# A cross-attention and expert kernel: keys and queries transposed by DMA instead of on TensorE

**Profiler page.** How to read it: one execution, slowest core, us unless ns; L and a number is a source line. 1 busy time by engine, 2 the same in 40 slices (tenths; PEclk the granted TensorE clock), 3 DMA queues, 4 the chain that set the end, 5 groups by cost and what they waited for, 6 DMA issues and landing times.

```text
span 305.4 us, 6443 instructions
## 1 busy us (share of the span) xinstructions
PE 261.7 (86%) x2202; PEld 161.5 (53%) x2202; DVE 266.1 (87%) x664; ACT 210.6 (69%) x426; POOL 208.2 (68%) x252
## 2 busy tenths in 40 slices
PE   0578889999998999773669999999999999999992
PEld 0357777777777777662323434444444444444440
DVE  5678888889999998879599999989998999989990
ACT  3478889999998999862688986645555465655641
POOL 2977889999998999875627876555554545454551
PEclk9999999999999999999999999999999999999998
DMA  3559500000000000000000000001000010001001
GB/s 76 164 155 298 145 3 1 3 2 2 0 2 4 2 0 2 2 4 0 0 0 4 0 0 2 0 0 36 2 0 0 0 36 0 0 3 34 0 3 34
DMA packets 10448, 7.81 MB, mean 26 GB/s; under 512 B 1664, under 2 KB 9904, under 8 KB 10416
## 3 DMA queue, kind: packets, MB, share of 16 engines
q1 hardware_dynamic: 9840, 7.39, 8.5%
q10 hardware_dynamic: 576, 0.01, 0.1%
HBM read 6.35 MB, written 1.05 MB: 24 GB/s over the span
## 4 chain that ended last, share of the span: by engine, by line
PE 57%; DVE 28%; issue 8%; POOL 4%; DMA 1%; ACT 1%; POOLq 0%; DVEq 0%
PE bank L956 11%; PE bank L958 10%; PE bank L957 10%; PE bank L840 5%; DVE mx L569 5%; PE bank L829 4%; PE bank L861 4%; PE bank L979 3%; DVE bank L796 3%; DVE x1s L596 3%; PE bank L850 3%; DVE gated L800 3%; PE bank L876 2%; DVE att L588 2%; PE bank L877 2%
## 5 line engine op out<-in xcount | busy, mean ns | idle before, releaser
L362 POOL TENSOR_TENSOR hidl<-hid,hidh 128x512 f16<-128x512 f32 x64 | 74.1, 1158 | 65.7 <-ACT hidh L490 65.7
L306 POOL TENSOR_TENSOR probl<-prob,probh 128x512 f16<-128x512 f32 x64 | 75.5, 1182 | 1.9 <-ACT prob L408 1.9
L504 ACT ACTIVATE silu<-bank,b1a 128x512 f32<-128x512 f32 x64 | 43.7, 683 | 40.3 <-PE bank L958 40.2
L796 DVE TENSOR_SCALAR bank<-bank,b1b 128x512 f32<-128x512 f32 x64 | 48.3, 754 | 6.0 <-PE bank L958 3.7
L956 PE MATMUL bank<-xh,w1h 128*128 128x512 f16 x128 | 49.0, 382 | 3.1 <-DVE hid L805 2.5
L408 ACT ACTIVATE probh<-bank 128x512 f16<-128x512 f32 x64 | 38.1, 595 | 17.2 <-PE bank L861 17.2
L957 PE MATMUL bank<-xh,w1l 128*128 128x512 f16 x128 | 48.8, 381 | 0.0
L958 PE MATMUL bank<-xl,w1h 128*128 128x512 f16 x128 | 48.8, 381 | 0.0
L490 ACT ACTIVATE hidh<-hid 128x512 f16<-128x512 f32 x64 | 40.2, 629 | 12.1 <-DVE hid L805 11.3
L805 DVE SCALAR_TENSOR_TENSOR hid<-bank,gated 128x512 f32<-128x512 f32 x64 | 44.2, 691 | 2.2
L840 PE MATMUL bank<-kqT 27*128 27x128 f16 x256 | 35.4, 305 | 11.8 <-DVE mx L569 10.7
(11 more groups left out here) (124 smaller groups left out, 541.4 us busy)
## 6 DMA issues: line engine op xcount, KB each, us to landing
call<-in_ctx_dram SPq DMA_DIRECT2D x16, 128.0 KB, 2.2
w1f<-in_L_ffn_w_dram SPq DMA_DIRECT2D x1, 2048.0 KB, 9.6
xall<-in_x_dram SPq DMA_DIRECT2D x16, 64.0 KB, 2.1
out_dram<-outb SPq DMA_DIRECT2D x4, 256.0 KB, 2.3
b2r<-in_L_ffn_b_dram SPq DMA_DIRECT2D x2, 8.0 KB, 3.0
len_i<-in_itok_Bx_dram ACTq DMA_DIRECT2D x1, 8.0 KB, 3.0
kb<-in_L_xattn_b_dram ACTq DMA_DIRECT2D x1, 0.5 KB, 3.1
gx<-in_g_xattn_dram ACTq DMA_DIRECT2D x1, 0.5 KB, 4.0
```

What stands on the lines that cost most here:

```text
L306: nc.gpsimd.tensor_tensor(probl[par][:, i, :, :], prob[par][:, i, :, :], probh[par][:, i, :, :], ALU.subtract).then_inc(lo_ready, 1)
L362: nc.gpsimd.tensor_tensor(hidl[e % HID_SLOTS][:, :], hid[e % 2][:, :], hidh[e % HID_SLOTS][:, :], ALU.subtract).then_inc(hidl_ready, 1)
L796: nc.vector.tensor_scalar(p_hb[par][:, :], p_hb[par][:, :], b1b[:, e:e + 1], W_SCALE * (1.0 - LIMIT), ALU.add, ALU.max).then_inc(lin_ready, 1)
```

**Starting point.**

| | before |
|---|---|
| median of 3 runs | 307.22 us (307.19 to 307.27) |
| time of the profiled execution | 307.19 us |
| span of the profiled execution | 305.4 us |
| PE busy | 261.7 us (86%) |
| DVE busy | 266.1 us (87%) |
| ACT busy | 210.6 us (69%) |
| POOL busy | 208.2 us (68%) |
| 60 to 75 us, of 15 us: PE, DVE, ACT, POOL busy | 13.81, 13.46, 13.58, 13.98 us |
| `front_T`, L829 on PE, keys and queries, 128 matmuls | 9.7 + 10.1 us |
| `evacuate_front`, L402 on ACT, 16 copies | 16.2 us, 1013 ns each |
| granted TensorE clock | 0.995 of full speed |

**Computes.**

```python
Q, Kh, Vh = heads(layernorm(x)) * dh**-0.5, heads(k_mem), heads(v_mem)
logits = einsum('bhqd,bhkd->bhqk', Q, Kh) + b + MASK_VALUE * (1 - valid)
x = x + tanh(g_xattn) * merge(softmax(logits) @ Vh)
xn = rmsnorm(layernorm(x)) * norm_scale
gates = softmax of the 4 largest of (xn @ wg + bg), spread over the 16 experts
h = xn @ w1 + b1                      # per expert, even and odd columns a and b
y = (min(a, 7) * sigmoid(1.702 * a) * (clip(b, -7, 7) + 1)) @ w2 + b2
out = x + tanh(g_ffn) * (x + sum over experts of gates * y)
```

**Patch.** SyncE issues two DMA transposes per batch, from `kst` and `qst` straight to `kqT`, 128 x 512 f16 each. The eight TensorE transposes, their PSUM bank and the ACT copy are gone. `kqT` has three buffers in place of two. What waited for the copy now waits for the DMAs, and `keys_hi` waits for the transposes that read the buffer before. SyncE issues the loads of later batches between the transposes, and the expert weights (3 MB) after the transposes of batch 6.

```diff
+KQT_SLOTS = 3
-        kqT = ring("kqT", [S, 2, NB, S], F16)
+        kqT = ring("kqT", [S, 2, NB, S], F16, KQT_SLOTS)
...
+        def wait_kqT(eng, b):
+            eng.wait_ge(kqT_in[b % 2], 32 * (b // 2 + 1))
...
-            for t in range(1, B // 2):
-                for par in range(2):
-                    sp.wait_ge(ctx_in[par], 16 * t)
-                    sp.wait_ge(x_in[par], 16 * t)
-                    load(2 * t + par, par)
-            sp.dma_start(w1f[:, :].rearrange("p (e n) -> p e n", e=E), w1.rearrange("e h n -> h e n")).then_inc(w1_in, 16)
-            sp.dma_start(w2f[:, :].rearrange("p (e n) -> p e n", e=E), w2.rearrange("e h n -> h e n")).then_inc(w2_in, 16)
+            def load_next(b):
+                if b < B:
+                    sp.wait_ge(ctx_in[b % 2], 16 * (b // 2))
+                    sp.wait_ge(x_in[b % 2], 16 * (b // 2))
+                    load(b, b % 2)
...
+            def front_T(b):
+                if b >= 2:
+                    wait_kqT(sp, b - 2)
+                if b >= KQT_SLOTS:
+                    sp.wait_ge(exp_done, NB * (b - KQT_SLOTS) + NB)
+                for a, (side, ready) in enumerate(((kst, k_ready), (qst, q_ready))):
+                    sp.wait_ge(ready, b + 1)
+                    sp.dma_start_transpose(kqT[b % KQT_SLOTS][:, a, :, :],
+                                           side[b % 2][:, :, :].rearrange("p h r -> p (h r)")).then_inc(kqT_in[b % 2], 16)
+
+            for b in range(2, 4):
+                load_next(b)
+            for b in range(B):
+                front_T(b)
+                if b == 6:
+                    load_weights()
+                load_next(2 * b + 4)
+                load_next(2 * b + 5)
...
                 act.wait_ge(ctx_in[par], 16 * (half + 1))
+                if not early(b, 2):
+                    wait_kqT(act, b - 2)
...
-            def evacuate_front(b, par):
-                act.wait_ge(kqT_done, b + 1)
-                nc.scalar.activation(kqT[par][:, :, :, :].rearrange("p a j s -> p (a j s)"), p_kqT, ACT.Copy).then_inc(kqT_ready, 1)
...
                 dve.wait_ge(max_read, NB * b + NB)
-                dve.wait_ge(kqT_done, b + 1)
+                wait_kqT(dve, b)
...
-            def front_T(b, par):
-                pe.wait_ge(k_ready, b + 1)
-                pe.wait_ge(q_ready, b + 1)
-                if not early(b, 1):
-                    pe.wait_ge(kqT_ready, b)
-                for a, side in enumerate((kst, qst)):
-                    flat = side[par][:, :, :].rearrange("p h r -> p (h r)")
-                    for j in range(NB):
-                        c = (a * NB + j) * S
-                        last = nc.tensor.transpose(p_kqT[:, c:c + S], flat[:, j * 128:(j + 1) * 128], idh[:, :])
-                last.then_inc(kqT_done, 1)
-
             def logits(b, par, i):
                 if i == 0:
-                    pe.wait_ge(kqT_ready, b + 1)
+                    wait_kqT(pe, b)
...
-                if exists(2):
-                    front_T(b + 2, par)
```

More of the change, by code:

```diff
@@ L156, in flamingo_block @@
         p_max, p_exp = bank[0:2], bank[2:4]
-        p_kqT = bank[4][:, :].bitcast(F16)
         p_q2T = bank[5][:, :].bitcast(F16)
@@ L178, in flamingo_block @@
             "st1_ready mv1_ready var1_ready rs1_ready qf_ready qhi_ready q_ready khi_ready k_ready vhi_ready v_ready")
-        kqT_done, kqT_ready, mhi_ready, q2_ready, q2T_done, q2T_ready = sems(
-            "kqT_done kqT_ready mhi_ready q2_ready q2T_done q2T_ready")
+        kqT_in, mhi_ready, q2_ready, q2T_done, q2T_ready = sems(
+            "kqT_in0 mhi_ready q2_ready q2T_done q2T_ready")
+        kqT_in = (kqT_in, sem("kqT_in1"))
         max_done, max_read, exp_done, prob_ready = sems("max_done max_read exp_done prob_ready")
@@ L253, in _, with load_weights @@
                 sp.dma_start(dst, src).then_inc(s, 16)
-            for t in range(1, B // 2):
-                for par in range(2):
-                    sp.wait_ge(ctx_in[par], 16 * t)
-                    sp.wait_ge(x_in[par], 16 * t)
-                    load(2 * t + par, par)
-            sp.dma_start(w1f[:, :].rearrange("p (e n) -> p e n", e=E), w1.rearrange("e h n -> h e n")).then_inc(w1_in, 16)
-            sp.dma_start(w2f[:, :].rearrange("p (e n) -> p e n", e=E), w2.rearrange("e h n -> h e n")).then_inc(w2_in, 16)
+            def load_next(b):
[3 more added lines that the diff above has]
+                    load(b, b % 2)
+            def load_weights():
+                sp.dma_start(w1f[:, :].rearrange("p (e n) -> p e n", e=E), w1.rearrange("e h n -> h e n")).then_inc(w1_in, 16)
+                sp.dma_start(w2f[:, :].rearrange("p (e n) -> p e n", e=E), w2.rearrange("e h n -> h e n")).then_inc(w2_in, 16)
+            def front_T(b):
[15 more added lines that the diff above has]
+                load_next(2 * b + 5)
             for n in range(G):
@@ L447, in _ @@
             nc.scalar.activation(tg[:, :], gx[:, :], ACT.Tanh).then_inc(tanh_ready, 1)
-            for b in range(2):
-                evacuate_front(b, b)
             act.wait_ge(ns_in, 16)
@@ L477, in step @@
                         expert_hi(e)
-                if exists(2):
-                    evacuate_front(b + 2, par)
             run_batches(act, step)
@@ L839, in logits @@
                 for j in range(NB):
-                    last = nc.tensor.matmul(p_max[i % 2][:, j * S:(j + 1) * S], kqT[par][r, 1, j, :], kqT[par][r, 0, j, :],
+                    last = nc.tensor.matmul(p_max[i % 2][:, j * S:(j + 1) * S], kqT[b % KQT_SLOTS][r, 1, j, :], kqT[b % KQT_SLOTS][r, 0, j, :],
                                             start=True, stop=True)
@@ L860, in shifted_logits @@
                 for j in range(NB):
-                    last = nc.tensor.matmul(p_exp[i % 2][:, j * S:(j + 1) * S], kqT[par][r, 0, j, :], q2T[par][r, j, :],
+                    last = nc.tensor.matmul(p_exp[i % 2][:, j * S:(j + 1) * S], kqT[b % KQT_SLOTS][r, 0, j, :], q2T[par][r, j, :],
                                             start=True, stop=True)
@@ L901, in _ @@
             pe.wait_ge(id_ready, 2)
[L902 to L906, removed]
+            for i in range(NB):
                 logits(0, 0, i)
```

**After the run.**

| | before | after |
|---|---|---|
| median | 307.25 us (307.19 to 307.3) | 313.16 us (313.12 to 313.52) |
| span of the profiled execution | 305.4 us | 311.3 us |
| PE, ACT busy | 261.7, 210.6 us | 248.1, 195.9 us |

What follows compares the result with a forecast made beforehand. The prediction took the attention step as a loop between DVE and PE, all four engines about nine tenths busy. It summed 307.2 - 0.7 + 3.1 + 1.9 = 311.5 us, range 305.5 to 328.

Steps and rivals of the forecast that it cites:

- a loss of 3.1 us in the middle steps: Middle batches: the queries' transpose comes 0.44 us late, half counted, 0.22 us a step, 3.1 us over 14 steps.
- The gain of 0.7 us: Attention stage: without the eight transposes PE gains about 0.05 us a step, 0.7 us over 14 steps.
- the start: Batch 0: queries ready at about 8.2 us, used at 10.43; nothing hides a 4.1 us transpose, so 1.9 us lost.
- this collision: Expert weights, queued ahead of batch 7's transposes, may add a microsecond or two; not counted in the sum.
- the latency: A queries' transpose, queued behind the keys', guessed at 4.1 us, between a plain load's 2.2 us and twice as much.
- The slack of 3.66 us: Middle batch: query rows ready at 58.08 us, first product reads their transpose at 61.74, leaving 3.66 us.
- The way to a faster kernel: Transposes landing in 2.2 us like a load lose nothing anywhere; about 306 us; chance of a faster kernel 0.22.
- a transpose of 6 us: The same sum with each transpose taking 6 us in place of 4.1 gives 326 us.
- the eight TensorE transposes were hidden: Attention stage: transposes end at 52.05 us, shift rows PE needs next at 51.98, so what is removed is mostly hidden.

**Why the sum came out near, from terms that did not.**

The kernel went from 307.25 to 313.16 us. The forecast was 311.5 us, in a range from 305.5 to 328, slower. The direction was right and the time lies in the range, but that the sum came within 1.7 us is luck: its largest term, a loss of 3.1 us in the middle steps, did not occur, and the largest loss measured, 3.6 us behind the weights, stood outside the sum. The gain of 0.7 us did not occur either, and the start came out near in part by causes that were not in its term.

**The main cause: 3.6 of the 5.9 us come from one transfer.** The expert weights, 3 MB, are issued right behind the transposes of batch 6. Those of batch 7 are issued 5 us later and land only when the weights are through; TensorE stands still for 4.05 us, and that one step takes 11.3 us in place of 7.7. With the same bytes in eight pieces between the transposes of batches 6 to 13 the kernel took 309.59 us, 3.57 less. The order in one queue is not all of it: with the weights issued from ScalarE's queue, 1.3 us before the transposes of batch 6, the kernel took 316.61 us, and those transposes landed 8.1 and 11.5 us after their issue in place of 2.4. The first product to read them came 14.2 us after the weights' issue, beside 14.3 us when they shared a queue. What is shared is the DMA engines, whose share of busy time stood at 0.99 to 1.15 from 52 to 62 us there, and at 1.04 to 1.10 from 56 to 64 us in the changed kernel. In the Trainium skill, DMA: Bandwidth & Descriptors, section Issuing engines are not separate DMA queues, says that DMAs of all issuing engines run on the same 16 DMA engines and interleave; the run with two queues agrees, as the transposes' packets ran among the weights' from 55 us on. The prediction named this collision and gave it "a microsecond or two", outside its sum: right in kind, too small by about half.

**The start: 2.3 us, forecast 1.9.** Nothing hides the latency for batch 0, as forecast. It splits in three. 0.4 us lie ahead of any transposing: the second input load ends a wait of 0.38 us which the profile of the kernel before does not have; it may be a difference between executions, and why is open. 1.0 us is the path from ready keys to the first product, 4.0 us by DMA against 2.9 by TensorE and ACT. The other 0.9 us come right after, where the shift rows of batch 0 take 1.63 us in place of 0.45; they end 0.06 us after a select of GpSimd's ends, in the kernel before the first of two, here the second. So of the 1.9 us that were to come from the transposes' latency 1.0 came, and that the total is near is luck. With batches 0 and 1 back on TensorE and the weights in pieces the kernel took 307.48 us, ratio 1.0 (0.999 to 1.001), so that the start and the weights are all there is.

**The middle steps: forecast a loss of 3.1 us, measured none.** The step that failed is the latency. I put a transpose at 4.1 us, between a plain load and twice that. It lands 2.4 to 2.5 us after its issue by the median, as a load of 128 KB does, and since the key transpose is issued 1.3 us earlier the queries' does not stand behind it. The slack of 3.66 us that I had read was right; from batch 5 on the transpose leaves 1.2 us of it unused as a rule, and 0.2 and 0.1 us in batches 10 and 13, where it came later. The way to a faster kernel that I had named, a transpose as fast as a load and about 306 us, thus had the latency nearly right (2.4 us, not 2.2), and fails by the weights and by the start, where the issue of the key transpose holds SyncE for 1.29 us and the queries' waits. (For a transpose of 6 us my sum comes to 326.7 us, not 326; nothing hangs on it.)

**The gain: forecast 0.7 us, measured none.** That the eight TensorE transposes were hidden was right, and it is the reason why 13.6 us of PE time and 14.7 us of ACT time bought nothing. PE's next work waits for the shift rows on DVE, which need the last maxima; the transposes filled that wait. In a middle step the wait was 0.25 us with them and is 1.20 us without. With the transposes and the copy left out of batches 2 to 15 and nothing in their place, the kernel took 307.18 us, ratio 0.9999 (0.999 to 1.0008). So no version of this change that keeps the step's order could have gained in the middle steps. The chain of waits, the profile's list of what ran last at each moment, had these transposes with 0.96 us in every step: it walks back along the engine that was busy last, and a wait of almost the same length beside it does not show.

**What to carry to other kernels.**

Before moving work off a busy engine, look at what the next instruction of that engine waits for: if another engine's result comes at the same moment, the work stands in a wait and its removal returns that wait. A small DMA on the path of the step is as fast as its latency only while the DMA engines are free, so a large load that nobody needs soon is cut into pieces and placed between the small ones (309.59 us in place of 313.16 here). Giving it another queue did not keep the small ones in time here (316.61 us, with the large load issued closer before them). At the start of a pipeline nothing hides a latency, so the first one or two rounds may keep the shorter path.

**What the runs showed of the hardware.**

- A DMA transpose of 128 x 512 f16 from SBUF to SBUF lands 2.4 us after its issue by the median (26 of 32 within 2.41 to 2.54), but holds SyncE for 1.19 to 1.29 us as a rule, where a plain load held it for 0.33 to 0.53 us. Behind 3 MB of weights in the same queue the issue itself took 4.59 us; with the weights in the other queue the two took 1.26 and 1.57 us, and the data were late all the same.
- Two transposes of 128 KB, issued while 3 MB were under way, landed 8.5 and 4.5 us after their issue from the same queue, and 8.1 and 11.5 us after it from another. On the same queue their packets ran behind nearly all of the weights' (from 64.8 us on); from the other queue they ran among the weights' packets from 55 us on, but not fast enough to be in time.
- A small DVE instruction (128 x 16) took 1.63 us in place of 0.45 us at the start. In the kernel before it ended at 14.42 us, 0.06 us after a GpSimd select that ended at 14.36; in the kernel after at 17.00 us, 0.06 us after the next select, which ended at 16.94; with batches 0 and 1 back on TensorE at 14.85 us, again 0.06 us after a select. That it waits for the select is read from these times and wasn't tested.
